# Moving two decay differences behind the z product, and a weight rounding between the exponentials, in a Mamba-style mixer

### What is the reference?

```python
x = layernorm(x + mixer(x))        # the stage of the change
x = layernorm(x + xattn(x, ctx))
x = layernorm(x + ffn(x))

def mixer(x):                      # 48 heads of 64, state 128, 64 tokens a sequence
    z, xc, B, C, dt = split(rms(x) @ in_proj_w.T)
    xc = silu(conv4(xc))
    dt = softplus(dt + dt_bias)
    # scan: h = exp(A*dt) * h + B x ;  y = C h + D x   (h starts at ssm_state)
    y = rms(y) * silu(z)
    return x + y @ out_proj_w.T
```

### Which lines change?

Differences 2 and 3 of a batch leave the end of the batch step and stand in the next step behind its z product and ahead of its scan. ScalarE's rounding of the next z weights leaves its place behind exponentials 2 and 3 and the SiLU table load, and stands ahead of those exponentials, so between the second and the third of the batch.

```diff
@@ TensorE
             for k in range(PAIRS):
                 if k:
                     gate_in(k)
+                    for i in batch_after(k - 1)[2:]:
+                        difference(i)
                 scan(k)
                 if k:
                     initial(k)
...
                 if k >= 1:
                     out_proj(k - 1)
-                for i in batch_after(k)[2:]:
-                    difference(i)
@@ ScalarE
             for k in range(PAIRS):
+                if 2 <= k + 1 < PAIRS:
+                    round_zh(k + 1)
                 if k >= 1 and len(batch_after(k - 1)):
                     for i in batch_after(k - 1)[2:]:
                         decay(i)
                     act.preload_act_table_set(SILU)
-                if 2 <= k + 1 < PAIRS:
-                    round_zh(k + 1)
                 if k >= 1:
                     square(k - 1)
```

### What did one profiled run look like?

How to read it: one execution, slowest core, us unless ns; L and a number is a source line. 1 busy time by engine, 2 the same in 40 slices (tenths; PEclk the granted TensorE clock), 3 DMA queues, 4 the chain that set the end, 5 groups by cost and what they waited for, 6 DMA issues and landing times.

```text
span 282.3 us, 6095 instructions; the slowest of 8 cores (279.9 to 282.3 us)
## 1 busy us (share of the span) xinstructions
PE 250.6 (89%) x2266; PEld 201.9 (72%) x2266; DVE 212.9 (75%) x368; ACT 158.2 (56%) x290; POOL 178.5 (63%) x176
## 2 busy tenths in 40 slices
PE   0798599999999999999999999969987999989981
PEld 0676476888688768786877688748865687879971
DVE  0689568899988959995998978973469999464463
ACT  2476748744874687468563874433254667534430
POOL 0589854699979847984895769973447993300000
PEclk9999879999999999999999999998999999999997
DMA  6942695755637362524251313000000000000011
GB/s 145 209 129 51 142 145 159 190 189 149 178 101 200 127 192 69 138 75 142 65 141 51 124 45 127 19 0 2 1 0 2 2 2 2 2 0 3 1 37 37
DMA packets 21831, 23.97 MB, mean 85 GB/s; under 512 B 6850, under 2 KB 18886, under 8 KB 21802
## 3 DMA queue, kind: packets, MB, share of 16 engines
q1 hardware_dynamic: 20522, 22.29, 30.1%
q10 hardware_dynamic: 1280, 1.30, 2.0%
HBM read 22.75 MB, written 0.82 MB: 83 GB/s over the span
## 4 chain that ended last, share of the span: by engine, by line
PE 61%; DVE 16%; issue 9%; ACT 6%; POOL 3%; DMA 2%; SPq 0%; POOLq 0%; DVEq 0%; ACTq 0%
PE psum L398 32%; PE psum L500 10%; PE psum L477 4%; DVE acc L1140 4%; PE psum L452 3%; DMA ident<-k_ident 2%; PE psum L680 2%; DVE raw_d L1161 2%; PE psum L723 1%; ACT e_sb L833 1%; ACT L960 1%; PE psum L407 1%; DVE mx L1264 1%; DVE ce L1171 1%; DVE pr L1259 1%
## 5 line engine op out<-in xcount | busy, mean ns | idle before, releaser
L1140 DVE SCALAR_TENSOR_TENSOR acc<-psum,par,acc 128x504 f32<-128x504 f32 (+2 forms) x72 | 52.7, 732 | 6.9 <-ACT acc L841 5.0
L500 PE MATMUL psum<-wo_raw,yz 128*128 128x256 f32 x192 | 45.3, 379 | 0.0
L500 PEld LDWEIGHTS psum<-wo_raw,yz 128*128 128x128 f32 x192 | 36.2, 189 | 5.6
L398 PE MATMUL psum<-xh,zh 128*128 128x512 f32 x96 | 37.4, 431 | 2.0 <-DVE yz L1185 2.0
L1386 POOL TENSOR_TENSOR wx<-wx_raw,wx 128x256 fp32r<-128x256 f32 x24 | 18.8, 788 | 31.3 <-ACT wx L821 31.1
L1469 POOL TENSOR_TENSOR ssq<-ssq,sq 128x512 f32<-128x512 f32 x23 | 32.9, 1432 | 8.2 <-ACT sq L916 8.2
L398 PE MATMUL psum<-xh,wx 128*128 128x512 f32 x96 | 36.9, 425 | 1.2 <-DVE acc L1144 1.2
L1402 POOL TENSOR_TENSOR gd<-g_sb,dd 128x512 f32<-128x512 f32 x24 | 33.3, 1389 | 0.5
L1410 POOL TENSOR_TENSOR e_sb<-e_sb,gd 128x512 f32<-128x512 f32 x24 | 31.6, 1316 | 2.7 <-ACT e_sb L833 0.9
L1382 POOL TENSOR_TENSOR rl<-rl,mhalf 128x1 f32<-128x1 f32 (+2 forms) x8 | 5.2, 648 | 42.2 <-DVE rl L1232 42.2
L841 ACT ACTIVATE acc<-psum,par 128x512 f32<-128x512 f32 x24 | 18.7, 778 | 19.3 <-PE psum L398 19.3
(11 more groups left out here) (184 smaller groups left out, 606.4 us busy)
## 6 DMA issues: line engine op xcount, KB each, us to landing
eb<-ec_rows SPq DMA_DIRECT2D x24, 256.0 KB, 4.4
zr_raw<-zr SPq DMA_DIRECT2D x24, 192.0 KB, 3.6
wx_raw<-wx SPq DMA_DIRECT2D x24, 128.0 KB, 3.8
wo_raw<-wo SPq DMA_DIRECT2D x24, 128.0 KB, 2.7
raw_d<-f_wd SPq DMA_DIRECT2D x3, 256.0 KB, 3.6
raw<-f_wg SPq DMA_DIRECT2D x2, 352.0 KB, 3.7
raw<-f_wu SPq DMA_DIRECT2D x2, 352.0 KB, 4.9
out<-xo SPq DMA_DIRECT2D x4, 128.0 KB, 1.8
```

Of the source, the lines that this page charges most:

```text
L398: last = pe.matmul(into, lhs, rhs, start=i == 0, stop=i == len(parts) - 1)
L500: last = pe.matmul(b_o[t // 2][:, t % 2 * D:(t % 2 + 1) * D], yz[:, k % 2, t * P:(t + 1) * P], wo_raw[:, k % O_RAW], start=k == 0 and t % ...
L1140: dve.scalar_tensor_tensor(a3[:, :, j:S], x3[:, :, 0:S - j], par[:, k, TAPS - 1 - j:TAPS - j], a3[:, :, j:S], ALU.mult, ALU.add).then_inc( ...
```

### What were the times without the change?

| what | before |
|---|---|
| time, median of 3 runs | 284.7 us (283.43 to 284.72) |
| profiled execution | 284.12 us |
| its span, slowest core | 282.3 us (cores 279.9 to 282.3) |
| TensorE matmul busy | 250.6 us (89%) |
| VectorE / ScalarE / GpSimd busy | 212.9 (75%) / 158.2 (56%) / 178.5 us (63%) |
| chain that ended last | PE 61%, DVE 16%, issue 9%, ACT 6% |
| idle before difference matmuls, whole kernel | 6.5 us in 13 waits for an exponential, 2.6 us in 3 of issue, 0.6 us in 1 for VectorE |
| table load of ScalarE | 1.28 us each |
| z product in step 10 | six matmuls, the first two starting at 103.27 and 103.50 us |

### What was predicted before the run?

The prediction took TensorE to bound the mixer loop, idle only in batch steps. Three batches gaining about 0.7 us each summed to 2.1 us; it forecast 282.6 us, with a range from 281.2 to 284.2 us.

### Did it help?

The kernel now needs 1.0% less time.

The changed kernel takes 282.14 us (median of 8 runs, 280.62 to 284.07) against 285.03 us for the kernel before (median of 8 runs). The ratio is 0.9897, with a 95% interval from 0.9867 to 0.9928, so 2.9 us less, between 2.1 and 3.8 us. The profiled execution took 281.23 us; its slowest core had a span of 279.4 us, and the median of the eight cores fell from 281.0 to 277.4 us.

A forecast was written before the change was run, and what follows sets the result against it.

The forecast's parts named there:

- the forecast sum: Whole kernel: three batches (steps 9, 13 and 17) gain about 0.7 us each, 2.1 us.
- The z product fills the wait, and the last exponential becomes the limit: Batches of steps 9, 13, 17: z product fills TensorE's 0.58 us wait; initial-state product then awaits four exponentials; gain 0.6 to 0.75 us.
- Steps 1 and 5 gain nothing: Batches of steps 1 and 5: difference 2 had no wait in front of it, so these two gain nothing.
- the rounding was only a cost on ScalarE: Batch on ScalarE: four exponentials (2.28 us) plus the rounding (0.53 us) after 101.80 us end at 104.61 us.
- The later table load could delay the SiLU of z and the gate: All five batches: SiLU of z and VectorE's gate some 0.65 us later, costing 3.3 us against 2.1 gained, near 286 us.

### Why was the prediction right on the time, and where its steps were wrong?

The main cause of the gain: in a batch step TensorE stood idle until ScalarE had loaded the exponential table and made the first exponential, and the next z product, which needs nothing of the batch, now runs in that time. (A step is measured from the start of its initial-state product to that of the next, as the median of the eight cores, and the loop from the product of step 2 to that of step 20.) Four of the five batch steps took 8.48 to 8.72 us before and 7.87 or 7.88 us after, 2.89 us less in all, and step 16 went from 7.91 to 6.82 us. The time fell from 285.03 to 282.14 us, ratio 0.9897 (0.9867 to 0.9928); 282.6 us had been forecast, with a range from 281.2 to 284.2. That the time came so close is in part luck: the forecast sum was 2.1 us from three batches, the loop gained 3.9 us with a fourth batch and step 16, and the slowest core kept 2.9 us of it.

1. *The z product fills the wait, and the last exponential becomes the limit.* Right in mechanism and size. The forecast was 0.6 to 0.75 us for a batch; the batch of step 17 gave 0.62 us, those of steps 9 and 13 0.84 and 0.83 us. In all five batches the initial-state product now waits 0.41 us for the last exponential. With three matmuls (0.69 us) added ahead of the first difference, the kernel before kept its batch steps (8.49, 8.71, 8.71 and 8.49 us), and the changed kernel went back to 8.56 us and a ratio of 1.0029: what a batch gains is TensorE's idle time. Of the gain in steps 9 and 13, 0.24 us is another thing: moving the rounding alone took these steps from 8.72 to 8.48 us.

2. *Steps 1 and 5 gain nothing, because difference 2 had no wait in front of it there.* Right for step 1 (8.96 us before, 8.90 after), wrong for step 5, which gave 0.60 us. The step that failed took one core's order of waits as fixed. On the core whose rows were read, core 3, and on three more, TensorE stood idle for 0.6 us ahead of difference 0 of step 5, and the output product behind it came later too, which hid the wait of difference 2; on the other four cores difference 0 was on time and difference 2 waited 0.58 us. Differences 0 and 2 of step 5 in the kernel before, first core 3, then core 2:

```profile
72.21 0.69 PE L398 MATMUL psum<-dmv,sta 84*128 84x512 f32 x2 [0.59 <-issue]
74.39 0.99 PE L398 MATMUL psum<-dmv,sta 84*128 84x512 f32 x2
```

```profile
71.10 0.63 PE L398 MATMUL psum<-dmv,sta 84*128 84x512 f32 x2
74.04 0.99 PE L398 MATMUL psum<-dmv,sta 84*128 84x512 f32 x2 [0.58 <-ACT e_sb L833]
```

All eight took the same 8.48 to 8.50 us, since ScalarE's table load and exponential set the step in either case. After the change difference 0 was on time on all eight, and the batch gained as the others did. Rows of a second core, with the other order of waits and the same length, would have shown that the idle time was there.

3. *The sum was three batches of 0.7 us, 2.1 us; the rounding was only a cost on ScalarE, 0.53 us ahead of exponential 3.* This term was missed. With the differences moved alone the batch steps were as short as in the changed kernel (7.86 to 8.08 us), and yet nothing was gained: ratio 1.0013, loop 126.44 us against 126.14 before and 122.25 after. VectorE then waits 3.46 us for the rounding, forms the remainder (what the rounding cut off the z weights), and starts its first work on the initial-state product 2.20 us after that product in place of 0.98 us; the step behind each batch grows by 0.26 to 0.39 us. VectorE is late beyond it, as it has hardly any idle time in the steps in which it also prepares the feed-forward weights (busy for 96 to 98% of steps 11, 12, 15 and 16): steps 11 and 15 grow by 0.4 us each and step 16 takes 8.35 us. Holding back VectorE's remainder alone, in the changed kernel, brought the same back: 6.81 to 6.83 us behind a batch, 8.36 us in step 16, loop 125.99 us, ratio 1.013. The rounding alone gave 0.9989. So both halves are needed: one makes the gain, the other puts 0.56 us of VectorE's work into its idle time so that the gain is kept. On ScalarE the rounding cost nothing, as the third exponential waited 0.23 us for its difference behind it.

4. *The later table load could delay the SiLU of z and the gate (286 us).* It didn't bind: behind the batch of step 9 the SiLU ended at 107.18 us and the gate began at 107.32 us. It was close: with the differences alone and the remainder placed behind the gate, the gate waited 0.40 us for the SiLU.

5. *Step 16* was not in the forecast at all, and gave 1.09 us. There TensorE waits for VectorE's convolution taps (1.23 us on core 5 before). The same two VectorE instructions were 0.42 and 0.67 us shorter after the change, because each met GpSimd's work at another moment: the short one came when the GpSimd instruction under way was nearly done, and took 0.21 us in place of 0.88 us. This is a matter of how the two engines happen to stand against each other. With the rounding moved alone, this short instruction came 0.2 to 0.3 us earlier, ended with the same GpSimd instruction as before, and step 16 stayed at 7.90 us; but no run changes GpSimd's order, and so the 1.09 us are read from the traces and not isolated.

The two sums together, 2.89 and 1.09 us less 0.09 us in the other steps, are 3.9 us of the loop; the time shows 2.9 us (2.1 to 3.8). Outside this stretch the cores differ. Step 0, ahead of the first batch, took 0.95 us longer at the median, with a mean granted clock of 0.72 on five cores in place of three. In step 21 VectorE's remainder meets a GpSimd instruction: where it waits, it takes 2.30 us and not 0.55 us, and the step 8.67 us or more in place of 7.00 us or less. Five cores waited in full before and one after, but that one became the slowest core (10.26 us in step 21, with a granted clock of 0.83). The two kernels that place the remainder differently (held back in the changed kernel, or behind the gate with the differences moved alone) have ratios (1.013 and 1.0147) above what their loops say; in seven of their ten executions the slowest core had a mean granted clock of 0.948 to 0.954. Whether the order of the work brings these lower clocks about stays open.

### What carries over to other kernels?

When an engine waits in a fixed place for a chain on another engine (here a table load and an exponential), move work that depends on neither into that place, and then look at which engine feeds the next step: the gain lasts only if that engine's work has moved into idle time as well, and each half alone may measure as nothing. Read a wait on more than one core before calling it absent: the same lost time can stand before another instruction. In a chain where VectorE has no idle time left, an instruction's own length may hold a wait for GpSimd.

### What did the runs show of the hardware that was not expected?

A VectorE sum of two 24-column operands took 0.18 us on its own and 0.88 us when it met a GpSimd instruction under way, ending 0.04 us after it (1.31 us at its longest, in the changed kernel with the remainder held back). In the kernel before, 126 of the 127 such sums that took over 0.24 us, on all eight cores, ended 0.04 us after the GpSimd instruction that they met. The wait is inside the instruction's duration, so that the idle columns of the profile don't show it. The Trainium skill, page "SBUF — State Buffer", section "SBUF: two separate sides", says that VectorE instructions with two SBUF inputs and GpSimd instructions that read SBUF share a pair of ports that is held by whichever starts first for its whole length, while the other is blocked. The trace agrees: 148.99 us behind 148.95 us before the change, 145.34 behind 145.30 after it. In step 21 either engine can be the one that waits: VectorE's remainder takes 2.30 us beside a GpSimd addition of 1.88 us, or 0.55 us beside one of 2.31 us. The recorded starts lie within 0.02 us of each other, so they do not show which was first.
